# Moving a batch's output store, its gate load and the added second accumulator to earlier slots of the attention loop

## The diff under test

Three moves, all in the attention stage; no work is added or taken away. In the third group (j = 2) the output's store is issued behind the copies for q, ahead of the maxima's rows and of the copies for k, where it had been the last of the group. In the fourth group (j = 3) the load of the gate is issued first, ahead of the copies for the second pair of heads and of the maxima's rows, where it had been behind both. GpSimd issues the addition of the second accumulator in slot 2 of the fourth group, where it had been slot 5.

```diff
         def step(b, j):
             g = G * b + j
             outs = has(b, 1, "x0")
+            if j == 3:
+                if isinstance(b, int) and b == 0:
+                    rows_added(sp)
+                sp.wait_ge(y_stored, 16 * b)
+                sp.dma_start(gate[:], acc_v[b]).then_inc(acc_loaded, 16)
             if follows(b, j, 1):
 
                 sp.wait_ge(sc_done, 2 * GH * g)
...
             stack_max(1, BANK["max1"], turn(b, j, "max1") + 1, j % 2)
             if j == 3:
-                if isinstance(b, int) and b == 0:
-                    rows_added(sp)
-                sp.wait_ge(y_stored, 16 * b)
-                sp.dma_start(gate[:], acc_v[b]).then_inc(acc_loaded, 16)
                 for tt in range(2):
                     load_x(b, tt)
...
             if has(b, j, "q"):
                 stack_up(0, BANK["q"], turn(b, j, "q") + 1, j % 2, 0)
+            if j == 2 and outs:
+                sp.wait_ge(y_done, TT * b)
+                sp.dma_start(out_v[b - 1], gate[:]).then_inc(y_stored, 16)
             if has(b, j, "max0"):
                 stack_max(0, BANK["max0"], turn(b, j, "max0") + 1, (j + 1) % 2)
...
-            if j == 2 and outs:
-                sp.wait_ge(y_done, TT * b)
-                sp.dma_start(out_v[b - 1], gate[:]).then_inc(y_stored, 16)
...
                 low_probs(GH * g + h, pair)
-                if s == 5 and j == 3:
+                if s == 2 and j == 3:
                     pool.wait_ge(acc_loaded, 16 * (b + 1))
                     pool.dma_start(gate[:], acc2_v[b], accum_op=ALU.add).then_inc(acc_added, 16)
```

## The program it belongs to

```python
x = L0_attn_hidden_states                       # (8, 512, 512) f32
xn = _layernorm(x)
s = _L0_attn_ref(xn, ...)                       # 16 heads of 32, softmax over 512
g = _silu(_L0_ffn_ref(xn, ...))                 # 32 experts, 4 of them a token, plus a shared one
x = x + s * g
```

## Baseline

| what | value |
|---|---|
| profiled execution | 1587.69 us |
| its span | 1585.9 us |
| TensorE matmul busy | 1466.0 us (92%) |
| VectorE busy | 1026.5 us (65%) |
| GpSimd busy | 975.7 us (62%) |
| ScalarE busy | 936.3 us (59%) |
| DMA issue to landing, gate load (1 MB, median) | 5.4 us |
| the same, second accumulator added (1 MB) | 10.3 us |
| the same, output store (1 MB) | 4.7 us |
| the same, one k_hi copy (128 KB) | 3.5 us |

### Its profile

The page is one execution under the profiler, slowest core; times in us unless marked ns, Lnnn a source line. Parts: engine busy times, 40 slices in busy tenths (PEclk is TensorE's granted clock), DMA queues, the critical chain, the costliest instruction groups (busy, mean ns, idle before and its releaser), DMA issues.

```text
span 1585.9 us, 23435 instructions
## 1 busy us (share of the span) xinstructions
PE 1466.0 (92%) x7572; PEld 1173.3 (74%) x7572; DVE 1026.5 (65%) x1682; ACT 936.3 (59%) x1281; POOL 975.7 (62%) x590
## 2 busy tenths in 40 slices
PE   4999999989899999899999999999999999999975
PEld 3788777768778788766777777778777777777744
DVE  6766777512332222488788688788787887787782
ACT  3444433314444344377867777778777777777772
POOL 1444444454545655377677687687686776777783
PEclk9999999989999999999999999999999999999997
DMA  8344444529999896525444454436336255354432
GB/s 289 110 169 171 166 178 183 211 61 284 312 284 259 238 267 157 97 51 141 100 113 131 81 133 120 92 107 150 69 110 163 47 142 131 63 150 111 98 110 67
DMA packets 106318, 234.61 MB, mean 148 GB/s; under 512 B 19584, under 2 KB 20608, under 8 KB 101904
## 3 DMA queue, kind: packets, MB, share of 16 engines
q1 hardware_dynamic: 87296, 203.29, 43.1%
q0 software_dynamic: 18960, 30.52, 10.1%
HBM read 120.98 MB, written 61.97 MB: 115 GB/s over the span
## 4 chain that ended last, share of the span: by engine, by line
PE 62%; DMA 10%; DVE 10%; issue 8%; ACT 5%; POOL 3%; SPq 1%; DVEq 0%; POOLq 0%; ACTq 0%
PE gu L617 10%; PE pv L1554 9%; PE aux L1154 9%; DMA xs<-xn_rows,tokens 6%; PE mx L1532 6%; PE sc L1543 5%; PE tp L647 5%; PE aux L1164 4%; PE aux L1567 4%; PE yp L921 4%; DMA k_stack<-k_lo 3%; DVE neg_max L1419 3%; ACT probs L1279 2%; PE gup L906 2%; DVE p_hi L1382 2%
## 5 line engine op out<-in xcount | busy, mean ns | idle before, releaser
L1492 POOL TENSOR_TENSOR p_lo<-probs,p_hi 128x1024 fp32r<-128x1024 f32 x256 | 621.4, 2431 | 232.8 <-DVE p_hi L1382 150.1
L1279 ACT ACTIVATE probs<-sc 128x1024 f32<-128x1024 f32 x256 | 261.8, 1023 | 113.8 <-PE sc L1543 108.8
L1419 DVE TENSOR_REDUCE neg_max<-mx 128x2 f32<-128x1024 f32 x256 | 311.2, 1216 | 25.6 <-PE mx L1532 24.1
L1554 PE MATMUL pv<-p_hi,v_cols 128*96 128x512 f32 x512 | 206.2, 403 | 7.6 <-POOL p_lo L1492 7.3
L1554 PE MATMUL pv<-p_lo,v_cols 128*96 128x512 f32 x512 | 204.4, 399 | 0.0
L1532 PE MATMUL mx<-k_stack,q_stack 96*128 96x512 f32 x512 | 167.1, 407 | 27.9 <-DVE neg_max L1419 15.3
L1382 DVE CAST p_hi<-probs 128x1024 fp32r<-128x1024 f32 x144 | 130.7, 908 | 94.1 <-ACT probs L1279 85.9
L1543 PE MATMUL sc<-q_stack,k_stack 98*128 98x512 f32 x512 | 168.3, 410 | 10.2 <-ACT probs L1279 7.7
L788 POOL DMA_INDIRECT acc_rows<-ys,tokens x64 | 93.8, 1466 | 127.2 <-ACT ys L852 108.0
L275 POOL DMA_INDIRECT slot_table<-entry,slot_no x128 | 128.3, 1002 | 43.4 <-issue 43.4
L906 PEld LDWEIGHTS gup<-xt,raw_gu 128*128 128x128 f32 x1024 | 145.6, 199 | 5.7 <-issue 2.3
(11 more groups left out here) (180 smaller groups left out, 3111.8 us busy)
## 6 DMA issues: line engine op xcount, KB each, us to landing
raw_gu<-in_W_gate_dram SPq DMA_DIRECT2D x32, 512.0 KB, 4.5
raw_gu<-in_W_up_dram SPq DMA_DIRECT2D x32, 512.0 KB, 6.0
raw_dn<-in_W_down_dram SPq DMA_DIRECT2D x32, 512.0 KB, 8.2
q_stack<-q_hi SPq DMA_DIRECT2D x128, 128.0 KB, 3.2
k_stack<-k_hi SPq DMA_DIRECT2D x128, 128.0 KB, 3.5
xT_hi<-xT SPq DMA_DIRECT2D x9, 1024.0 KB, 5.1
xT_lo<-xT SPq DMA_DIRECT2D x9, 1024.0 KB, 9.0
xin<-in_x_dram SPq DMA_DIRECT2D x8, 1024.0 KB, 8.4
```

The lines of the kernel that those rows point to most:

```text
L1279: act.activation(probs[pair][:], sc[:], ACT.Exp, scale=SCALE).then_inc(exp_done, 1)
L1419: dve.tensor_reduce(neg_max[h // 2][:, h % 2, 2 * tp:2 * tp + 2], mx[:], AX.X, ALU.max, negate=True).then_inc(mx_read, 1)
L1492: pool.tensor_tensor(p_lo[pair][:], probs[pair][:], p_hi[pair][:].bitcast(F32), ALU.subtract).then_inc(plo_done, 1)
L1554: last = pe.matmul(pv[h % 2][0:VW, :], v_cols[c // 2][:, 2 * pair + n, (c % 2) * 2 + h // 2, first:first + 3, :] .rearrange("p b d -> p (b ...
```

## Measured

New time over old: 0.9877, so faster.

The kernel after took 1568.36 us (median of 4 runs, 1565.17 to 1571.06) against 1588.51 us before (4 runs, 1583.91 to 1590.48): a ratio of 0.9877 with a 95% interval of 0.9853 to 0.9901, which is 19.5 us of 1588.5. The span of the profiled execution fell from 1585.9 to 1566.0 us.

What follows compares the result with a forecast made beforehand. TensorE was taken to set the pace of the slots, so its transfer waits count in full. Gains of 4.9 us (end) and 8 (k_stack waits), less 1 (maxima's rows), made about 12 us: 1578 us predicted, range 1570 to 1587.

Steps and rivals of the forecast that it cites:

- this wait, 11.8 us in all: Once in each of seven batches TensorE stood still until a copy into k_stack had landed, 11.8 us in all.
- ScalarE's wait before the last Silu, 4.9 us: At the end, after the last batch, ScalarE waited 4.9 us for the last addition; the whole was counted as gain.
- 4.9 + 8 - 1, about 12 us: Forecast gain: 4.9 us at the end, about 8 from TensorE's k_stack waits, less 1 for the maxima's rows.
- 17 us as the most that could be gained: Upper limit of the gain, 17 us, set against maxima's rows landing late in every batch; slower by over 0.2% had 0.08.
- of the 11.8 us about 8: Of TensorE's k_stack waits about 8 us would be gained, as other waits of the same slots would show.
- The copies' delay itself: The k_stack copy was issued at 1443.75 us while the second accumulator's addition, landing 10.3 us after issue, still moved its megabyte.
- The 1 us taken off for the maxima's rows behind the store: Two rows of maxima now stand behind the store and the next group's first scores need them: 1 us of loss.
- making room: The store is issued some 6 us earlier, ahead of the maxima's rows, and the gate load takes the store's old place.

## Afterwards

### Why the prediction was right in direction and wrong in size

The main cause of the result is that the addition of the second accumulator no longer runs beside the copies for k. That took 17.7 of some 20 us out of one slot in each of seven batches, slot 1 of the first group in batches 1 to 7, in which TensorE waited for the last of these copies. Undoing this move alone, with the store and the load left early, brought back the wait (11.4 us) and left 0.9994 of the time before.

The prediction named this wait, 11.8 us in all, and ScalarE's wait before the last Silu, 4.9 us, and both are gone. It added up 4.9 + 8 - 1, about 12 us, and named 17 us as the most that could be gained. Its range (1570 to 1587 us) missed 1568.36 us, and the step that failed is one term of the sum: "of the 11.8 us about 8, since other waits of the same slots will show once this one is gone". These 8 us measured 17.7. The term was mis-sized in two ways.

First, no other wait showed: in the mean over batches 1 to 6 no other slot of the loop moved by more than 0.1 us, and the freed slot ran at TensorE's pace: in the kernel after, a repeated value product of 1.43 us (12 matmuls that make a share of the values) made it 1.2 us longer.

Second, the row of a wait was taken for the whole price of waiting. The seven slots lost 17.7 us, 5.8 more than the 11.8 of the row. In four of them the granted clock was 0.76 to 0.79 over the slot, and they took 6.7 to 7.2 us; in two others with nearly the same wait it was 1.00, and they took 5.4 and 5.6. In the four the clock fell to 0.50 behind the wait, and the value product that follows it took 2.18 to 2.56 us, where it took 1.43 in the three others. When the old kernel's wait was filled with a repeated product, the clock stayed at 1.00 in all seven slots and the kernel became 0.3% faster although it did 10 us of work more (seven times 1.43). The Trainium skill, TensorE: Matmul & The Clock Gate, section "HAM oscillation — how this bites in real kernels", describes, for a kernel with longer waits than these, a wait for a transfer after which the next matmuls start at the lower clock. The trace agrees in part: the 12 matmuls took 2.18 to 2.56 instead of 1.43 us, but in the slot read closely the first 0.8 us behind the wait still ran at 1.00, and in three of the seven slots the clock did not fall. Why it falls behind some of these waits and not behind others is open.

The copies' delay itself was read rightly. Beside the addition the last copy for k took 6.2 to 6.5 us from issue to landing in the seven batches, and 3.1 us once the addition was moved. The issue of the addition was read from a register move at 1437.0 us; the transfer itself was issued at 1439.17 us in that batch, so it overlapped the copies by more than the prediction said. The Trainium skill, DMA: Bandwidth & Descriptors, section "Queues, rings and completion order", says that a DMA engine takes turns between the queues that have work for it; the addition goes through another queue than the copies, and the longer landing agrees with that, though no run here shows the engines' turns themselves.

The end: 4.9 us were counted. ScalarE's wait is gone, and the Silu follows the last exponential 4.4 us sooner. At the end of the span 3.3 us of it arrive, since the last output products took 11.34 instead of 10.30 us: they ran at half the clock for their first 5.7 us, against 3.4 before. The last group itself became 0.8 us longer, at a mean granted clock of 0.80 instead of 0.84. This is one profiled execution of each kernel, and why the lower clock lasted longer at the end is open.

The 1 us taken off for the maxima's rows behind the store was not needed: their waits made 2.4 us, against 2.9 before. And what the prediction passed over as making room the gain cannot do without: with the addition alone moved, GpSimd stood 18.4 us in seven batches for the gate load, the fourth groups grew by 20.0 us, and the time was 0.9991 of that before. The early store and the early load together make the early addition free; that the load can be early only because the store is earlier too follows from the order of the waits in the code, and was not tried by itself.

In the profiled executions the terms add up as follows: 17.7 us from the seven slots, less 1.0 for the last two groups (0.2 and 0.8 us longer), and 1.3 from single slots elsewhere, 0.8 of it in the first batch, which has no such wait, make the 18.0 of the loop; with the 3.3 of the end, and less the 1.4 that the stages ahead of the loop took longer, this is 19.9 us, against 19.5 in the times.

### What to carry to other kernels

Price a wait of TensorE by the slot it lies in, against the same slot where the wait is absent, and not by its row alone; look at the granted clock of the slot, since half the clock behind the wait added half again here (5.8 us to 11.8). A large transfer that nobody waits for yet can hold up small ones that are waited for: look at what else is moving when a copy lands late, and move the large one. When its place depends on other transfers, move them with it: here moving the one member alone handed the wait to another engine.

### What the runs showed of the hardware

The same wait, of TensorE for a copy in one slot of each batch of the kernel before, had two prices. In batches 2, 3, 5 and 6 the slot took 6.7 to 7.2 us, at a mean granted clock of 0.76 to 0.79, and in batches 4 and 7, with nearly the same wait, 5.4 and 5.6 us, at a granted clock of 1.00. The value product behind the wait, 12 matmuls, took 2.18 to 2.56 us in the four and 1.43 in the two. Repeating a value product in that wait of the old kernel kept the clock up: seven slots at 1.00 instead of three, 3.7 us less for the seven although 10 us of products were added. One of the seven still held a wait of 1.6 us, and the clock stayed at 1.00 there too.

A copy of 128 KB took 6.2 to 6.5 us from issue to landing while a 1 MB addition issued by GpSimd was under way, and 3.1 us in the same place without it.
